# A routed FFN and shift-gate kernel: the last segment computed densely, gathers that add in the DMA, and new places for the interleaved work

## The chip, the cores and the metric

One core of one Trainium2 chip runs one program. The metric is device microseconds (us) of one execution, lower is better. Instruction queues named here: PE (TensorE matmul; PEld its weight loads), DVE (VectorE), ACT (ScalarE), POOL (GpSimd) and SP (SyncE, which only issues DMAs here).

## The reference

Four sequences of 1024 tokens by 128 features, f32. With LN the layer norm:

```python
x = x + 0.5 * ffn(LN(x))                       # first FFN
x = x + mix(LN(x), gate_W, value_W, gamma, beta)
x = x + 0.5 * ffn(LN(x))                       # second FFN, same weights
# ffn: logits = t @ router_w.T ; top 2 of 8 experts, softmax over the two
#      sum over the two of  weight * ( gelu(t @ w1[e]) @ w2[e] ),  w1[e] 128x256, w2[e] 256x128
# mix: v = x @ value_W.T ; 9 gates sigmoid(x @ gate_W.T), shifts 0,-32,-16,-4,-1,1,4,16,32
#      out = sum_s gate_s * roll(v, -s) ; LN(out) * gamma + beta
```

## The kernel before, in words

There are eight FFN calls (two layers by four sequences), called segments 0 to 7; segment n works on sequence n % 4. The residual `x_res` of all four sequences stays in SBUF. Between segment s and segment s+4 lies the mix of sequence s.

Segment 0 is **dense**: 16 rounds (8 experts by 2 halves of the tokens), each with `dense_up` (L441), the gelu of `dense_gelu` (L574), `dense_down` (L449) and `dense_add` (L739), which multiplies by the token's weight for that expert (zero for most) and adds into `x_res`.

Segments 1 to 7 are **routed**. DVE makes the normed rows (`norm`), chooses two experts per token (`choose`, L681) and gives each choice a row number in a list sorted by expert (`places`, L703; its output `slot` is written at L718). POOL then scatters the rows to DRAM (`scatter`, L901: 16 indirect DMAs of 128 rows). SP loads the sorted rows back (`load_rows`, L274) and the experts' first weights, two DMAs for a pair of tiles (`load_w1`, L282). PE works through 12 pairs of tiles (23 tiles): `turn_rows` (transposes), `up`, `down`; ACT copies the transposes, does the gelu and copies the result to `y` (`copy_y`, L522); SP stores `y` to DRAM (`store_y`, L293). POOL gathers both result rows of each token into a buffer `g` (`gather`, L914: 16 indirect DMAs), and DVE multiplies by the gate weight and adds into `x_res` (`combine`, L750).

The **mix** of a sequence is `norm2` on DVE, its transposes, 20 PE products (`mix_unit`, units 0 to 19), tanh on ACT, nine `gate` calls on DVE (L774), transposes back (`turn_mixed`), then `out_stats` and `out_add` on DVE (the latter adds beta over all 1024 columns, L800).

Every engine's order is written by hand. `(n, q)` means pair q of segment n: `ROUTER_AT`, `RANK_AT`, `NORM2_AT`, `MIXED_AT`, `UNITS_AT` (L53 to L62) say after which pair PE and ACT do the routing, ranking, transposes and products of other sequences; `LOAD_AT` (L64) says where in SP's queue `load_rows` stands; `MOVES` (L66) is POOL's order of scatters ("to") and gatherings ("from"). The DVE order is the list at L817 to L897. Each queue is in order: what stands behind a waiting instruction waits too. `store_y(n, 0)` waits for the gathers of segment n-2 (L296 to L298), because `ys` in DRAM has two copies.

Of the kernel before, what the change touches and what calls it, by code (L numbers as in the profile page):

```python
# [19 lines left out]
def macaron_program(nc, x_in, gate_W, value_W, gamma, beta, router_w, w1, w2, out):  # L20
# [13 lines left out]
    NSEG = 2 * BATCH  # L34
# [3 lines left out]
    CT = 2 * PAIRS // CHUNKS  # L38
    NU, ND, NTB, NY, NTH, NW = 3, 2, 2, 4, 6, 4
# [7 lines left out]
    ROUTER_IN = {0: 1, 7: 2}  # L47
    RANK_IN = {2: 1, 10: 2}
    MIXW_ROUNDS = (range(0, 4), range(4, 8), range(8, U))
    MIXW_IN = {8: 0, 9: 1, 10: 2}  # L50
# [8 lines left out]
    UNITS_AT = {0: {(1, 3): 4, (1, 4): 3, (1, 5): 3, (1, 6): 2, (1, 7): 2, (1, 8): 2, (1, 9): 2, (1, 10): 2}}  # L59
    UNITS_AT[1] = {(3, 0): 4, (3, 1): 2, (3, 2): 2, (3, 3): 2, (3, 4): 2, (3, 5): 2, (3, 6): 2, (3, 7): 2, (3, 8): 2}  # L60
    UNITS_AT[2] = {(4, 1): 4, (4, 2): 4, (4, 3): 4, (4, 4): 2, (4, 5): 2, (4, 6): 2, (4, 7): 2}
    UNITS_AT[3] = {(4, 10): 4, (4, 11): 4, **{(5, q): 2 for q in range(6)}}  # L62

    LOAD_AT = {(1, 7): 2, (2, 8): 3, (3, 9): 4, (4, 9): 5, (5, 9): 6, (6, 9): 7}  # L64

    MOVES = [("to", 1), ("to", 2), ("to", 3), ("from", 1), ("to", 4), ("from", 2)]  # L66
    for n in range(5, NSEG):
        MOVES += [("from", n - 2), ("to", n)]
    MOVES += [("from", NSEG - 2), ("from", NSEG - 1)]

    def units_at(n, q):

        for s, at in UNITS_AT.items():
            if (n, q) in at:
                before = sum(c for k, c in at.items() if k < (n, q))
                return s, range(before, before + at[n, q])
        return 0, range(0)

# [19 lines left out]
    xs = [nc.dram_tensor(f"xs{k}", (rows, D), F32, kind="Internal").ap() for k in range(2)]  # L98
# [4 lines left out]
    with ExitStack() as ctx:  # L103
# [18 lines left out]
        beta_b = sb("beta_b", [P, D])  # L122
# [3 lines left out]
        zeros = sb("zeros", [P, 4 * P])  # L126
# [5 lines left out]
        xn = sb("xn", [P, 2, TPS, D])  # L132
# [6 lines left out]
        xg = sb("xg", [P, 2, 2 * PAIRS, D])  # L139
# [3 lines left out]
        g = sb("g", [P, TOPK, TPS, D])  # L143
# [23 lines left out]
        wk = sb("wk", [P, RING, TOPK, TPS])  # L167
# [26 lines left out]
        s_gath = [sem(f"rows_gathered_{k}") for k in range(GROUPS)]  # L194
# [3 lines left out]
        s_comb, s_xn2 = sem("combined"), sem("xn2_ready")  # L198
# [7 lines left out]
        def turn_uses():  # L206
            keys = [("router", 0), ("route", 0, 0), ("route", 0, 1)]
            for i in range(NDENSE):
                if i in ROUTER_IN:
                    keys += [("route", ROUTER_IN[i], k) for k in range(2)]  # L210
                if i in MIXW_IN:
                    keys.append(("mixw", MIXW_IN[i]))
            for n in range(1, NSEG):
                keys += [("x", pair_of(n, 0)), ("x", pair_of(n, 1))]
                for q in range(PAIRS):
# [6 lines left out]
                    if (n, q) in ROUTER_AT:  # L222
                        keys += [("route", ROUTER_AT[n, q], k) for k in range(2)]
            return {key: i for i, key in enumerate(keys)}

        def product_uses():
            keys = [("dense", i, k) for i in range(NDENSE) for k in range(FH)]
            for n in range(1, NSEG):
                keys.append(("up", pair_of(n, 0)))
                for q in range(PAIRS):  # L230
                    if q + 1 < PAIRS:
                        keys.append(("up", pair_of(n, q + 1)))
                    s, units = units_at(n, q)
                    keys += [("mix", s, i) for i in units]
            return {key: i for i, key in enumerate(keys)}
# [5 lines left out]
        turn_at, product_at = turn_uses(), product_uses()  # L241
        assert sum(k[0] == "mix" for k in product_at) == 2 * U * BATCH

# [3 lines left out]
        def _(sp):  # L247
            def clear(k):
                for c in range(0, TILES, 4):
                    w = min(4, TILES - c)  # L250
                    sp.dma_start(xs_tiles[k][:, c:c + w, :],
                                 zeros[:, 0:w * D].rearrange("p (n d) -> p n d", d=D)).then_inc(s_xs0[k], 16)
# [50 lines left out]
            def store_out(n):  # L303
                for k in range(GROUPS):
                    sp.wait_ge(s_comb, (n - 1) * GROUPS + k + 1)
                    w = slice(seq_of(n) * TPS + k * TG, seq_of(n) * TPS + (k + 1) * TG)
                    sp.dma_start(out_tiles[:, w, :], x_res[:, w, :]).then_inc(s_out, 16)

# [3 lines left out]
            for n in range(1, NSEG):  # L312
# [7 lines left out]
                if n - 1 >= BATCH:  # L320
                    store_out(n - 1)
            store_out(NSEG - 1)
            sp.wait_ge(s_out, 16 * GROUPS * BATCH)

        @block.tensor
        def _(pe):
# [14 lines left out]

            def turn_rows(G):
# [7 lines left out]
                for t in range(tiles_of(G)):  # L350
                    i = pe.transpose(bank[:, t * P:(t + 1) * P], xg[:, n % 2, 2 * q + t, :], ident[:])  # L351
# [13 lines left out]
            def down(G):  # L365
                pe.wait_ge(s_uread, product_at["up", G] + 1)
                if G >= ND:
                    pe.wait_ge(s_yread, G - ND + 1)
                else:
                    pe.wait_ge(s_dread, NDENSE)  # L370
                for t in range(tiles_of(G)):
                    for k in range(FH):
                        i = pe.matmul(ps_d[:, G % ND, t * D:(t + 1) * D], hT[:, G % 2, t, k, :],  # L373
# [5 lines left out]
            def turn_norm(n):  # L379
                for k in range(2):  # L380
                    pe.wait_ge(s_xn, 2 * n + k + 1)
                    bank = turn_bank(("route", n, k))
                    for j in range(HT):
                        i = pe.transpose(bank[:, j * P:(j + 1) * P], xn[:, n % 2, k * HT + j, :], ident[:])
                    i.then_inc(s_turned, 1)

            def router(n):
                if n:
                    pe.wait_ge(s_cnt, n)
                src = xnT if n else xd  # L390
                for k in range(2):
                    pe.wait_ge(s_tevac, turn_at["route", n, k] + 1)
                    for j in range(HT):
                        i = pe.matmul(logits[:, k * HT + j, :], src[:, k, j * P:(j + 1) * P], rtT[:], start=True, stop=True)
                i.then_inc(s_lgt, 1)

            def rank(n):
                pe.wait_ge(s_cnt, n + 1)
# [37 lines left out]
            pe.wait_ge(s_ident, 1)  # L436
            pe.wait_ge(s_rt, 16)
            pe.transpose(turn_bank(("router", 0))[:, 0:E], rt_raw[:], ident[0:E, 0:E]).then_inc(s_turned, 1)
            def dense_up(i):
                half, e = divmod(i, E)  # L440
                if i == 0:  # L441
                    pe.wait_ge(s_w1d, 16)
                for k in range(FH):
# [3 lines left out]
            def dense_down(i):  # L447
                half, e = divmod(i, E)
                pe.wait_ge(s_uread, product_at["dense", i, FH - 1] + 1)  # L449
                if i >= ND:  # L450
                    pe.wait_ge(s_dread, i - ND + 1)
                elif i == 0:
                    pe.wait_ge(s_w, 16 * FH)
                for j in range(HT):
# [507 lines left out]
```

## Time and profile before

| | us |
|---|---|
| median of 3 runs | 487.56 |
| lowest, highest | 483.98, 487.89 |
| span of the profiled execution (first to last instruction) | 481.9 |

No time around the span is given for the profiled execution itself; the three runs lie 2.1 to 6.0 us above its span, the median 5.7. In the rows further down, a timeline row is: start, duration, engine, line, operation, output<-inputs, shape, count, and in brackets how long the engine had been idle and what released it. A windows row gives each engine's busy time in that stretch, then the mean granted TensorE clock, the DMA share and GB/s.

### The profile page before, as it was taken

How to read it: one execution, taken by the hardware profiler on the slowest of the kernel's cores; microseconds unless marked ns; L12 is line 12 of the kernel's file. 1: busy time of each engine (PE TensorE's matmuls, PEld its weight loads, DVE VectorE, ACT ScalarE, POOL GpSimd, SP SyncE). 2: the span in 40 equal slices, each digit the busy share in tenths (PEclk: the TensorE clock that was granted, in tenths of full speed). 3: DMA queues.
4: the chain of work that ended last, by engine and by line, in shares of the span. 5: the costliest groups of instructions: out<-in, count | busy, mean ns of one | idle time of the engine just before them, and what ended most of it. 6: DMA issues, size and time to landing. Idle time of an engine off the chain costs nothing. (4 is left out here: it accounts for less than half of the span.)

```text
span 481.9 us, 8829 instructions
## 1 busy us (share of the span) xinstructions
PE 363.4 (75%) x2224; PEld 289.1 (60%) x2224; DVE 297.5 (62%) x1114; ACT 186.0 (39%) x418; POOL 223.3 (46%) x232
## 2 busy tenths in 40 slices
PE   1999999989988849998699924999675983088600
PEld 1767676866768736776656724577564973087500
DVE  6837555756789582567699699996979350002222
ACT  1422333364664224655365611655422341033300
POOL 0005703720477605776273074076760777227374
PEclk9989899998999887999799976999975898589955
DMA  8932240231866574356733232634518573667522
GB/s 242 318 106 83 88 131 18 85 115 49 230 187 166 153 213 137 99 151 181 216 91 109 76 95 80 186 105 127 161 61 253 149 199 98 166 175 212 164 65 65
DMA packets 91838, 67.56 MB, mean 140 GB/s; under 512 B 7688, under 2 KB 88208, under 8 KB 91792
## 3 DMA queue, kind: packets, MB, share of 16 engines
q1 hardware_dynamic: 84624, 52.32, 38.0%
q0 software_dynamic: 7168, 14.69, 11.0%
q8 instruction: 21, 0.34, 0.3%
q14 instruction: 25, 0.20, 0.1%
HBM read 43.98 MB, written 23.00 MB: 139 GB/s over the span
## 5 line engine op out<-in xcount | busy, mean ns | idle before, releaser
L910 POOL DMA_INDIRECT xs<-xn,slot x112 | 110.8, 989 | 153.6 <-DVE slot L718 121.3
L922 POOL DMA_INDIRECT g<-ys,slot x112 | 111.4, 994 | 98.8 <-issue 73.8
L361 PE MATMUL ps_u<-xT,w1s 128*128 128x128 f32 x644 | 95.7, 296 | 6.1 <-ACT xT L504 4.5
L361 PEld LDWEIGHTS ps_u<-xT,w1s 128*128 128x128 f32 x644 | 87.8, 211 | 9.5 <-issue 5.0
L373 PE MATMUL ps_d<-w2s,hT 128*128 x644 | 89.3, 284 | 0.0
L520 ACT ACTIVATE hT<-ps_u 128x512 f32<-128x512 f32 x84 | 48.7, 580 | 103.0 <-PE ps_d L373 89.3
L755 DVE SCALAR_TENSOR_TENSOR x_res<-g,wk,x_res 128x128 f32<-128x128 f32 x112 | 33.5, 349 | 86.2 <-DMA g<-ys,slot 85.2
L373 PEld LDWEIGHTS ps_d<-w2s,hT 128*128 128x128 f32 x644 | 82.5, 200 | 2.4 <-issue 2.1
L425 PE MATMUL ps_u<-xm,mixT 128*128 128x512 f32 x160 | 76.9, 612 | 1.6 <-ACT xm L504 1.6
L351 PE MATMUL ps_t<-ident,xg 128*128 128x128 f32 x161 | 36.6, 309 | 39.1 <-issue 33.5
L351 PEld LDWEIGHTS ps_t<-ident,xg 128*128 128x128 f32 x161 | 21.1, 156 | 58.6 <-issue 49.0
L569 ACT ACTIVATE th<-ps_u 128x512 f32<-128x512 f32 x72 | 43.0, 597 | 21.4 <-PE ps_u L425 21.3
L504 ACT ACTIVATE xT<-ps_t 128x256 f32<-128x256 f32 x84 | 31.5, 374 | 46.9 <-PE ps_t L351 46.5
L781 DVE SCALAR_TENSOR_TENSOR prod<-th,v_pad 128x1024 f32<-128x1024 f32 x32 | 39.4, 1230 | 13.5 <-ACT th L569 12.9
L425 PEld LDWEIGHTS ps_u<-xm,mixT 128*128 128x128 f32 x160 | 29.0, 198 | 26.7 <-issue 23.1
L784 DVE TENSOR_TENSOR acc<-acc,prod 128x1024 f32<-128x1024 f32 x32 | 39.2, 1225 | 1.1
L456 PEld LDWEIGHTS ps_d<-w2s,hd 128*128 128x128 f32 x256 | 31.7, 196 | 8.3 <-issue 7.3
L746 DVE SCALAR_TENSOR_TENSOR x_res<-ps_d,w_all,x_res 128x128 f32<-128x128 f32 x64 | 18.0, 344 | 28.8 <-PE ps_d L456 28.4
L445 PE MATMUL ps_u<-xd,w1d 128*128 128x512 f32 x64 | 35.4, 685 | 0.0
L579 ACT ACTIVATE hd<-ps_u 128x512 f32<-128x512 f32 x32 | 19.1, 597 | 38.1 <-PE ps_u L445 38.1
L527 ACT ACTIVATE y<-ps_d 128x256 f32<-128x256 f32 x84 | 31.1, 370 | 6.5 <-PE ps_d L373 6.5
L456 PE MATMUL ps_d<-w2s,hd 128*128 128x128 f32 x256 | 31.5, 278 | 0.0
(91 smaller groups left out, 305.3 us busy)
## 6 DMA issues: line engine op xcount, KB each, us to landing
w1s<-in_L_ffn_w_dram SPq DMA_DIRECT2D x161, 128.0 KB
ys<-y SPq DMA_DIRECT2D x35, 256.0 KB
xg<-xs SPq DMA_DIRECT2D x7, 768.0 KB, 5.1
xg<-xs SPq DMA_DIRECT2D x7, 704.0 KB, 7.1
xs<-zeros SPq DMA_DIRECT2D x10, 256.0 KB, 4.1
x_res<-in_L_attn_x_dram SPq DMA_DIRECT2D x4, 512.0 KB, 5.2
out_dram<-x_res SPq DMA_DIRECT2D x16, 128.0 KB
xs<-xn,slot POOLq DMA_INDIRECT x112
```

What stands on the lines that cost most here:

```text
L351: i = pe.transpose(bank[:, t * P:(t + 1) * P], xg[:, n % 2, 2 * q + t, :], ident[:])
L361: i = pe.matmul(bank[:, c:c + P], w1s[:, G % NW, t, k * P:(k + 1) * P], xT[:, G % 2, t * P:(t + 1) * P], start=True, stop=True)
L373: i = pe.matmul(ps_d[:, G % ND, t * D:(t + 1) * D], hT[:, G % 2, t, k, :], w2s[:, bass.ds(held[G][t], 1), k * D:(k + 1) * D], start=(k == ...
L425: pe.matmul(bank, mixT[:, u, :], xm[:, k, :], start=True, stop=True).then_inc(s_u, 1)
L445: pe.matmul(bank, w1d[:, e, k * P:(k + 1) * P], xd[:, half, :], start=True, stop=True).then_inc(s_u, 1)
L456: t = pe.matmul(ps_d[:, i % ND, j * D:(j + 1) * D], hd[:, i % 2, k, j * P:(j + 1) * P], w2s[:, e, k * D:(k + 1) * D], start=(k == 0), stop ...
L520: act.activation(hT[:, G % 2, 0:w, :, :], ps_u[:, n % NU, 0:w * FF], ACT.Gelu).then_inc(s_uread, 1)
L569: act.activation(th[:, (NS * s + u - 1) % NTH, k * HALF:(k + 1) * HALF], bank, ACT.Tanh, scale=0.5).then_inc(s_uread, 1)
L781: dve.scalar_tensor_tensor(to, t, 1.0, vs, ALU.add, ALU.mult).then_inc(s_gate, 1)
L784: t = dve.tensor_tensor(acc[:], acc[:], prod[:, u % 2, :], ALU.add)
L910: pool.indirect_dma_start(out=xs[n % 2], out_offset=bass.IndirectOffsetOnAxis(ap=slot[:, n % RING, k, j:j + 1], axis=0), in_=xn[:, n % 2, ...
L922: pool.indirect_dma_start(out=g[:, k, j, :], out_offset=None, in_=ys[n % 2], in_offset=bass.IndirectOffsetOnAxis(ap=slot[:, n % RING, k, j ...
```

## The change

Segment 7 is no longer routed: it gets the 16 dense rounds, all behind the last pair of segment 6 (`ROUNDS_AT` is empty, so `LATE` holds all of them). The gathers add into `x_res` in the DMA; the gate weight travels as column 129 of each scattered row and ACT applies it as the scale of `copy_y`; since the two choices of a token carry different weights, POOL first copies the normed rows to a second buffer. Beta is added by a POOL DMA. The reciprocal root is done in two steps (one of higher order) in place of three. All places, and the DVE and POOL orders, are new.

```diff
-    NSEG = 2 * BATCH
+    NSEG = 2 * BATCH - 1
+    TAIL = NSEG
+    W = D + 1
...
-    ROUTER_AT = {(1, 4): 3, (2, 6): 4, (4, 4): 5, (5, 2): 6, (6, 1): 7}
-    RANK_AT = {(1, 6): 3, (2, 11): 4, (4, 6): 5, (5, 4): 6, (6, 3): 7}
-    NORM2_AT = {(1, 3): 0, (3, 0): 1, (4, 1): 2, (4, 10): 3}
-    MIXED_AT = {(2, 0): 0, (4, 0): 1, (4, 9): 2, (5, 8): 3}
+    ROUTE_AT = {(1, 4): (3, 0), (1, 5): (3, 1), (2, 5): (4, 0), (2, 6): (4, 1), (3, 11): (5, 0), (4, 0): (5, 1), (5, 1): (6, 0), (5, 2): (6, 1), (6, 0): (7, 0), (6, 1): (7, 1)}
+    RANK_AT = {(1, 7): 3, (2, 7): 4, (4, 0): 5, (5, 2): 6}
+    NORM2_AT = {(1, 2): 0, (2, 9): 1, (4, 0): 2, (4, 10): 3}
+    MIXED_AT = {(2, 0): 0, (3, 6): 1, (4, 10): 2, (5, 8): 3}
+    UNITS_AT[0] = {(1, 4): 4, (1, 5): 2, (1, 6): 3, (1, 7): 1, (1, 8): 3, (1, 9): 5, (1, 11): 2}
+    UNITS_AT[1] = {(2, 9): 2, (2, 10): 2, (3, 0): 2, (3, 2): 5, (3, 3): 7, (3, 4): 2}
+    UNITS_AT[2] = {(4, 0): 3, (4, 1): 3, (4, 2): 1, (4, 3): 5, (4, 5): 4, (4, 6): 4}
+    UNITS_AT[3] = {(4, 10): 3, (5, 0): 3, (5, 1): 2, (5, 2): 5, (5, 3): 2, (5, 4): 2, (5, 5): 2, (5, 7): 1}
+    ROUNDS_AT = {}
+    LOAD_AT = {(1, 2): 2, (2, 8): 3, (3, 7): 4, (4, 11): 5, (5, 9): 6}
+    MOVES = [("to", 1), ("to", 2), ("to", 3), ("beta", 0), ("from", 1), ("beta", 1), ("to", 4), ("from", 2), ("from", 3), ("to", 5), ("beta", 2), ("beta", 3), ("to", 6), ("from", 4), ("from", 5), ("from", 6)]
...
             def copy_y(G):
-                act.activation(y[:, G % NY, 0:w, :], ps_d[:, G % ND, 0:w * D], ACT.Copy).then_inc(s_yread, 1)
+                for t in range(tiles_of(G)):
+                    i = act.activation(y[:, G % NY, t, :], bank[:, t * D:(t + 1) * D], ACT.Copy,
+                                       scale=xg[:, n % 2, 2 * q + t, D:W])
+                i.then_inc(s_yread, 1)
...
             def places(n):
+                dve.tensor_scalar(xn[:, n % 2, 0, :, D:W]..., top[:, 5, :], 0.25, 0.25, ALU.mult, ALU.add)
+                dve.wait_ge(s_dup, 16 * n)
+                dve.tensor_scalar(xn[:, n % 2, 1, :, D:W]..., top[:, 5, :], -0.25, 0.25, ALU.mult, ALU.add)
                 dve.tensor_copy(slot[:, n % RING, :, :], slot_f[:]).then_inc(s_slot, 1)
...
             def out_add(s):
-                link(dve.tensor_tensor(x_seq(s), x_seq(s), beta_b[:]..., ALU.add))
+                dve.wait_ge(s_beta[s], 16)
...
             def norm2(s):
-                    dve.wait_ge(s_comb, GROUPS * s)
+                        dve.wait_ge(s_gath[1][c], 16 * TG * s)
...
             def scatter(n):
+                pool.wait_ge(s_xn, 2 * n + 2)
+                pool.dma_start(xn[:, n % 2, 1, :, 0:D], xn[:, n % 2, 0, :, 0:D]).then_inc(s_dup, 16)
                 pool.wait_ge(s_slot, n)
...
             def gather(n):
+                for k in range(TOPK):
+                    for c in range(GROUPS):
+                        if k:
+                            pool.wait_ge(s_gath[0][c], 16 * TG * n)
+                        for j in range(c * TG, (c + 1) * TG):
                             pool.indirect_dma_start(
-                                out=g[:, k, j, :], out_offset=None, in_=ys[n % 2],
+                                out=x_res[:, seq_of(n) * TPS + j, :], out_offset=None, in_=ys[n % 2],
+                                compute_op=ALU.add).then_inc(s_gath[k][c], 16)
+            def add_beta(s):
+                pool.wait_ge(s_xn2, 2 * s + 2)
+                pool.dma_start(x_seq(s), beta_b[:], accum_op=ALU.add).then_inc(s_beta[s], 16)
...
-            for i in range(NDENSE):
+            dense_add(0)
+            dense_add(1)
+            dense_add(2)
+            choose(1)
...
+            out_stats(1)
+            out_add(1)
+            norm(5)
+            norm2(2)
+            choose(5)
+            gate(2, 1)
+            gate(2, 2)
+            places(5)
...
+            norm2(3)
+            out_stats(2)
+            out_add(2)
+            norm(6)
```

The head also changes: SP issues the dense `w1` before the second sequence, and in segment 0 the routing of segments 1 and 2 is done in halves (`ROUTE_IN`). `weigh_all` and `dense_add` are used again for segment 7, `combine` is gone, and `load_rows` waits for the last `copy_y` of segment n-2 (the weight column is read there).

## Rows read from the trace of the kernel before

**Rows 1.** The page, busy time of each engine, share of the span, instructions.

```profile
PE 363.4 (75%) x2224; PEld 289.1 (60%) x2224; DVE 297.5 (62%) x1114; ACT 186.0 (39%) x418; POOL 223.3 (46%) x232
```

**Rows 2.** Windows: one stretch in segments 4 and 5.

```profile
232.00:304.00 72.00, 54.75 (x299) 41.68 (x300) 64.34 (x240) 30.86 (x68) 32.38 (x32) 0.84 0.39 111
```

**Rows 3.** PE timeline: start of segment 6, its last products, start of segment 7.

```profile
366.60 0.68 PE L351 MATMUL ps_t<-ident,xg 128*128 128x128 f32 x2 [8.65 <-issue]
...
399.62 2.76 PE L373 MATMUL ps_d<-w2s,hT 128*128 x20
420.84 0.68 PE L351 MATMUL ps_t<-ident,xg 128*128 128x128 f32 x2 [18.45 <-issue]
```

**Rows 4.** The chain that ended last: start, duration, what.

```profile
412.20 2.24 DMA xs<-xn,slot
...
414.46 4.88 DMA xg<-xs
```

**Rows 5.** PE timeline, segment 0: the first products of two rounds, two apart.

```profile
75.43 1.88 PE L445 MATMUL ps_u<-xd,w1d 128*128 128x512 f32 x4
...
82.43 1.88 PE L445 MATMUL ps_u<-xd,w1d 128*128 128x512 f32 x4
```

**Rows 6.** PE timeline: successive pairs, alone (first two), with two units (last two).

```profile
149.64 0.43 PE L351 MATMUL ps_t<-ident,xg 128*128 128x128 f32 x2
...
151.81 0.43 PE L351 MATMUL ps_t<-ident,xg 128*128 128x128 f32 x2
...
192.58 0.39 PE L351 MATMUL ps_t<-ident,xg 128*128 128x128 f32 x2
...
196.31 0.38 PE L351 MATMUL ps_t<-ident,xg 128*128 128x128 f32 x2
```

**Rows 7.** POOL timeline: first scatters of segments 5 and 6, last gather of all.

```profile
275.95 1.00 POOL L910 DMA_INDIRECT xs<-xn,slot  x1 [17.55 <-DVE slot L718]
...
338.40 1.00 POOL L910 DMA_INDIRECT xs<-xn,slot  x1 [2.97 <-DVE slot L718]
...
475.47 0.94 POOL L922 DMA_INDIRECT g<-ys,slot  x1 [0.30 <-issue]
```

**Rows 8.** SP timeline, segment 7: weight issues of successive two pairs.

```profile
429.18 3.70 SPq L291 DMA_DIRECT2D w1s<-in_L_ffn_w_dram  x4
...
434.24 3.86 SPq L291 DMA_DIRECT2D w1s<-in_L_ffn_w_dram  x4
```

**Rows 9.** DVE timeline: norm, two gates, choose, gate; places, gate; out_stats, out_add, norm, combine.

```profile
314.64 1.65 DVE L637 BATCH_NORM_STATS2 stats<-x_res 128x6 f32<-128x128 f32 x8
...
321.40 1.22 DVE L781 SCALAR_TENSOR_TENSOR prod<-th,v_pad 128x1024 f32<-128x1024 f32 x1
...
326.44 0.22 DVE L687 TENSOR_REDUCE top<-ps_r 128x8 f32<-128x64 f32 x1
...
329.64 1.22 DVE L781 SCALAR_TENSOR_TENSOR prod<-th,v_pad 128x1024 f32<-128x1024 f32 x1
...
335.44 0.29 DVE L706 TENSOR_TENSOR_SCAN incl<-carry,ps_r 128x64 f32<-128x64 f32 x1 [3.32 <-PE ps_r L403]
...
339.13 1.23 DVE L781 SCALAR_TENSOR_TENSOR prod<-th,v_pad 128x1024 f32<-128x1024 f32 x1
...
351.86 1.65 DVE L637 BATCH_NORM_STATS2 stats<-o_mix 128x6 f32<-128x128 f32 x8 [2.69 <-ACT o_mix L504]
...
358.62 1.22 DVE L800 TENSOR_TENSOR x_res<-x_res,beta_b 128x1024 f32<-128x1024 f32 x1
...
362.10 1.65 DVE L637 BATCH_NORM_STATS2 stats<-x_res 128x6 f32<-128x128 f32 x8
...
365.95 0.17 DVE L652 SCALAR_TENSOR_TENSOR rstd<-newton,rstd 128x8 f32<-128x8 f32 x1
366.15 0.17 DVE L650 TENSOR_TENSOR newton<-rstd 128x8 f32<-128x8 f32 x1
...
368.81 4.78 DVE L755 SCALAR_TENSOR_TENSOR x_res<-g,wk,x_res 128x128 f32<-128x128 f32 x16
```

More of the change, by code:

```diff
@@ L77, in units_at, with rounds_at @@
         return 0, range(0)
+    def rounds_at(n, q):
+        before = NDENSE + sum(c for k, c in ROUNDS_AT.items() if k < (n, q))
+        return range(before, before + ROUNDS_AT.get((n, q), 0))
+    LATE = range(NDENSE + sum(ROUNDS_AT.values()), 2 * NDENSE)
     def pair_of(n, q):
@@ L97, in macaron_program @@
     rows = TILES * P
-    xs = [nc.dram_tensor(f"xs{k}", (rows, D), F32, kind="Internal").ap() for k in range(2)]
+    xs = [nc.dram_tensor(f"xs{k}", (rows, W), F32, kind="Internal").ap() for k in range(2)]
     ys = [nc.dram_tensor(f"ys{k}", (rows, D), F32, kind="Internal").ap() for k in range(2)]
@@ L377, in down, with turn_norm, router @@
                 del held[G]
[L379 to L388, printed above, removed]
-                    pe.wait_ge(s_cnt, n)
[L390 to L395, printed above, removed]
+            def turn_norm(n, k):
+                pe.wait_ge(s_xn, 2 * n + k + 1)
+                bank = turn_bank(("route", n, k))
+                for j in range(HT):
+                    i = pe.transpose(bank[:, j * P:(j + 1) * P], xn[:, n % 2, 0, k * HT + j, 0:D], ident[:])
+                i.then_inc(s_turned, 1)
+            ranked = set()
+            def router(n, k):
+                if n and k == 0:
+                    pe.wait_ge(s_cnt, n)
+                if n - 1 in ranked:
+                    pe.wait_ge(s_slot, n - 1)
+                src = xnT if n % TAIL else xd
+                pe.wait_ge(s_tevac, turn_at["route", n, k] + 1)
+                for j in range(HT):
+                    i = pe.matmul(logits[:, k * HT + j, :], src[:, k, j * P:(j + 1) * P], rtT[:], start=True, stop=True)
+                if k:
+                    i.then_inc(s_lgt, 1)
             def rank(n):
+                ranked.add(n)
                 pe.wait_ge(s_cnt, n + 1)
@@ L495, in _ @@
                         mix_unit(s, i)
+                    for i in rounds_at(n, q):
+                        dense_up(i)
+                        if i > NDENSE:
+                            dense_down(i - 1)
                     if (n, q) in RANK_AT:
@@ L498, in _ @@
                 down(pair_of(n, PAIRS - 1))
+            for i in LATE:
+                dense_up(i)
+                if i > NDENSE:
+                    dense_down(i - 1)
+            dense_down(2 * NDENSE - 1)
         @block.scalar
@@ L851, in _ @@
             norm(4)
-            combine_all(1)
+            choose(4)
             norm2(1)
-            choose(4)
+            gate(1, 1)
             places(4)
-            for u in range(1, U):
-                gate(1, u)
-            combine_all(2)
-            norm2(2)
+            gate(1, 2)
+            gate(1, 3)
+            gate(1, 4)
+            gate(1, 5)
+            gate(1, 6)
+            gate(1, 7)
+            gate(1, 8)
+            gate(1, 9)
             out_stats(1)
             out_add(1)
+            norm(5)
+            norm2(2)
+            choose(5)
             gate(2, 1)
-            norm(5)
             gate(2, 2)
+            places(5)
             gate(2, 3)
-            choose(5)
             gate(2, 4)
-            places(5)
-            for u in range(5, U):
-                gate(2, u)
-            combine_all(3)
+            gate(2, 5)
+            gate(2, 6)
+            gate(2, 7)
+            gate(2, 8)
+            gate(2, 9)
             norm2(3)
@@ L876, in _ @@
             out_add(2)
+            norm(6)
             gate(3, 1)
             gate(3, 2)
-            norm(6)
+            choose(6)
             gate(3, 3)
+            places(6)
             gate(3, 4)
-            choose(6)
             gate(3, 5)
-            places(6)
-            for u in range(6, U):
-                gate(3, u)
+            gate(3, 6)
+            gate(3, 7)
+            gate(3, 8)
+            gate(3, 9)
             out_stats(3)
@@ L891, in _ @@
             norm(7)
-            combine_all(4)
             choose(7)
-            places(7)
-            combine_all(5)
-            combine_all(6)
-            combine_all(7)
+            weigh_all(7)
+            dense_add(16)
+            dense_add(17)
+            dense_add(18)
+            dense_add(19)
+            dense_add(20)
+            dense_add(21)
+            dense_add(22)
+            dense_add(23)
+            dense_add(24)
+            dense_add(25)
+            dense_add(26)
+            dense_add(27)
+            dense_add(28)
+            dense_add(29)
+            dense_add(30)
+            dense_add(31)
         @block.gpsimd
```

319 lines of the change are left out of this document (176 added, 143 removed).

## The prediction

> **What bounds the kernel now.** I read the page first: no engine is busy throughout, PE 75%, DVE 62%, POOL 46% of the span [rows 1]. So the time is set by what waits for what, and the next views are PE's timeline and the chain of waits. PE stands still 8.65 us before segment 6 and 18.45 us before segment 7 [rows 3]. The chain shows why: POOL's scatter, 2.24 us for its last rows to land, 4.88 us to load them back, and only then the segment's first transposes [rows 4]. A scatter starts when DVE has written `slot`: 275.95 for segment 5, 338.40 for segment 6, after POOL had idled [rows 7]. DVE is late because it is nearly full in between: in 232 to 304 it works 64.34 of 72 us, PE 54.75 [rows 2]. After the last product of segment 6, at 402.4 (399.62 + 2.76), 79.5 us follow to the end at 481.9: the wait, segment 7, its 16 gathers and the last adds.
>
> **Prices.** A dense round is 3.50 us ((82.43 - 75.43)/2) [rows 5]. A routed pair is 2.17 us alone and 3.73 with two units, so a unit is 0.8 [rows 6]. SP needs 5.06 us for the weights and store of two pairs, 2.53 a pair [rows 8]; a segment without units runs at that pace, not at PE's. A gather is 0.94 and 0.30 of issue [rows 7], 16 make 20 us; a scatter costs the same within 0.3 us. On DVE [rows 9]: norm 6.76, gate 2.52, choose 3.20, places 3.69, out_stats with out_add 10.24 (beta in it 1.22), combine 4.78.
>
> **The change, part by part.**
>
> *The tail.* The 18.45 us wait, 29 us of segment 7 and its gathers go. 16 rounds come behind segment 6: 16 x 3.50 = 56. Their inputs (`choose(7)`, `weigh_all`, the transposes at (6,0) and (6,1)) lie inside segment 6. Four adds (1.2, a quarter of a combine [rows 9]) and a store (2.2, as the rows of rows 4) follow: 59.5 to 60.5, I take 60.5. The gathers of 5 and 6, 40 us of POOL, lie under the 56. Against 79.5 this alone is -19.
>
> *DVE.* Each mixed sequence loses a combine (4.78) and the beta add (1.22). The reciprocal root has two steps fewer, 0.20 each [rows 9], so a norm is 6.36 and out_stats with out_add 8.6. Two small writes of the weight add 0.3 to places (4.0).
>
> *The row copy and beta by DMA.* The trace has no such DMA. Each has 8 times the rows of one indirect DMA. From below: POOL 0.94, landed 2.24 later. From above: eight times the POOL time, 7.5, and the landing, 10 in all. I take 2 us on POOL and 8 to landing, towards the upper end, since the data is that of eight scatters. Both ends stay in the range. What is queued behind: on POOL the scatter or gathering after it; on DVE, in `places`, the wait for the copy stands ahead of `slot`, and every gate behind it; in `out_add` the wait for beta holds DVE too.
>
> *The adding gathers.* Not in the trace either. From below 0.94, as the plain one writes as many bytes; from above twice, 1.88, if the second operand costs POOL as much as the first. I take 0.94, the nearest row; the other end is the rival on the other side.
>
> *Rows of 129 and the split `copy_y`.* The scatter and load rows [rows 4] are for 512 bytes, now 516. I take them unchanged; a load half as long again would be +2.4 at the start of segments 5 and 6, and the latter is covered by the hold on `store_y` below. Two small ACT copies for one large lie beside PE and SP work: 0, at worst 0.4 a pair where ACT is late.
>
> *The walk* (us from the start, with the prices above; position (n,0) takes 3.5, the segment's first transposes and products in it). Segment 0 ends at 86.4: its last two `dense_down` ended near 87.7 [rows 5], and routing in halves with the earlier w1 load takes 0 to 3 off, I take 1.5. The last add ends at 87.5 and norm2(0) at 93.9, as PE comes to (1,2): no stall.
> - Segment 1 ends at 136.2 (12 pairs, 20 units, routing). slot(3) 122, so POOL scatters until 142.4. gate(0,9) ends at 138.5.
> - Segment 2: the beta DMA comes only behind that scatter, landing at 150.4, so out_add(0) ends at 152.6 and norm(4) at 158.9. PE is at (2,5) at 151 and waits 7 us for norm(4): the first new stall. from 1: 145 to 167.6 landed; norm2(1) 173.9, PE at (2,9) waits some 2. beta 1, then the row copy of 4, landing at 184.5: slot(4) 185. Segment 2 ends at 184.
> - Segment 3: its rows are there early (LOAD at (2,8)). Gates until 213.5, out_add(1) 224.9, norm(5) 231.2; PE reaches (3,11) at 225.7 and waits 4.5. End 233.3. That is no earlier than before: what the late routing cost has only been moved.
> - Segment 4: from 2 is done by 228; from 3 runs 237 to 257, and only then POOL issues the row copy of 5, landing at 265. DVE has reached places(5) at 251.8 and waits 13 us there. slot(5) 265.3, against 275.6 before (POOL's first scatter less its issue [rows 7]): 10 us won. Gates until 284.4, norm2(3) 290.7, norm(6) 305.6. PE waits at (4,10) for both; the segment ends at 297.6, and segment 5 starts at once.
> - Segment 5: choose(6) at 312.7, slot(6) 321.2 against 338.1: 17 won. PE is done at 345. Scatter to 341.6, landed 343.8, rows loaded at 350.2 (4.88 and 1.5).
> - Segment 6 starts at 350.2, against 366.60: -16. `store_y(6,0)` now waits for from 4, which stands behind to 6: 341.6 + 20 + 2.5 = 364.2. SP is held with six pairs' weights loaded, then gives pair 6 at 369 and 2.53 a pair: end at 384.5, 18 before the 402.4.
>
> Sum: 384.5 + 60.5 = 445, of which -19 is the tail and -18 the middle. Against the span 481.9 that is -37. What lies around a span is 5.7 us by the median: 450.7, rounded to 451.
>
> **Rivals.**
>
> *Adding gathers cost POOL twice (slower than before).* At 0.94 more each, 16 gathers are 15 us longer. from 1 is directly on the path (+15, norm2(1) waits for it); from 2 then pushes from 3 (+5 beside its 10 us of slack) and from 3 itself delays the row copy of 5 (+15); from 4 holds `store_y(6,0)` (+15). 445 + 50 = 495, with 5.7 some 501. It decides from 0.75 us more a gather: three times 16 x 0.75 = 36 gives the 37 back. For it: nothing in the trace shows an add in a DMA, and each of the three gatherings is waited for. Against it: scatter and gather, with different sides indexed, cost the same (1.00 and 0.94) [rows 7], which looks like a fixed price per instruction.
>
> *The copies are cheap.* Landed in 2.2 us, the beta of 0 no longer holds out_add(0) (-4), slot(4) comes 6 earlier, slot(5) 6 earlier: with overlap some -14, 437. Against it: their bytes are those of eight scatters.
>
> *The tail doesn't pay.* If the dense rounds ran as the whole of segment 0 did, with its routing in between, they would not take 3.50; but in the tail only adds stand beside them. Even half a us more a round is +8 and stays in the first case.
>
> **How the numbers follow.** Forecast (440 to 462): 0.48. Copies cheap (under 440): 0.13. Copies or gathers dear (462 to 482.7): 0.24. All given back (within 1%): 0.05. Gathers twice as dear (over 492.4): 0.10. One per cent, 4.9 us, is about what a measurement of this kernel tells from no change. So faster 0.85, same 0.05, slower 0.10. The range 434 to 482 leaves out 0.15 above and about 0.06 below. The forecast's own range is 440 to 462.
>
> **What would show it.** The dense tail: from segment 6's last routed product to the last dense one 56 us, and no wait over 5 us on PE after it. DVE waiting some 10 us in places(5) for the row copy, and PE 5 to 7 us for norm(4) at (2,5) and norm(5) at (3,11). POOL cadence of an adding gather 1.24; at 1.6 or more my middle is wrong, at 2.2 the sign. SP's `store_y(6,0)` waiting for from 4. slot(5) near 265, slot(6) near 321; if they come no earlier than 275 and 338, only the tail's 19 us are left, 469 in all.

## The result, and the profile after

The changed kernel takes 487.83 us (median of 20 runs), the kernel before 484.75 in runs beside it: ratio 1.0078, 95% interval 1.0053 to 1.0103. It is slower by a little under one per cent, some 4 us; 451 had been forecast. The profiled execution has a span of 486.2 us, against 481.9 before and 445 in the walk.

Line numbers in a row are those of the kernel of its own run. From the page of the changed kernel: busy time, the two dearest groups on POOL, and the DMA issues that are new or changed (the last number is us from issue to landing).

```profile
PE 399.3 (82%) x2333; PEld 310.5 (64%) x2333; DVE 270.4 (56%) x1020; ACT 208.2 (43%) x480; POOL 256.8 (53%) x210
...
L1007 POOL DMA_INDIRECT x_res<-ys,slot x96 | 151.1, 1574 | 34.0 <-issue 29.0
L995 POOL DMA_INDIRECT xs<-xn,slot x96 | 94.9, 988 | 116.3 <-DVE slot L784 88.9
...
xn<-xn POOLq DMA_DIRECT2D x6, 512.0 KB, 5.3
xs<-zeros SPq DMA_DIRECT2D x10, 258.0 KB, 8.2
...
x_res<-beta_b POOLq DMA_DIRECT2D x4, 512.0 KB, 6.1
```

Against [rows 1] DVE's share fell and POOL's rose, although POOL issues 96 gathers and not 112. The reason stands in the first group: a gather that adds takes POOL 1.57 us in the mean, where a scatter of the same size still takes 0.99.

POOL's timeline after: first gathers of segment 1; the copy of segment 5's rows; first scatters of segments 5 and 6; first gather of segment 6.

```profile
144.45 1.61 POOL L1007 DMA_INDIRECT x_res<-ys,slot  x1 [0.30 <-issue]
146.37 1.53 POOL L1007 DMA_INDIRECT x_res<-ys,slot  x1 [0.30 <-issue]
...
276.44 1.59 POOL L986 DMA_DIRECT2D xn<-xn  x1
...
281.79 1.06 POOL L995 DMA_INDIRECT xs<-xn,slot  x1 [3.76 <-DVE slot L784]
...
344.72 1.04 POOL L995 DMA_INDIRECT xs<-xn,slot  x1 [22.00 <-DVE slot L784]
...
429.51 1.54 POOL L1007 DMA_INDIRECT x_res<-ys,slot  x1 [5.09 <-DMA ys<-y]
```

The scatters of segments 5 and 6 start at 281.8 and 344.7, six us later than the 275.95 and 338.40 of [rows 7]; the walk had 265 and 321. So the middle lost time where it was to gain 17.

DVE's timeline after: first instructions of norm2(2), of the second weight column in places(5), and of choose(6), with the waits ahead of them.

```profile
248.12 1.64 DVE L696 BATCH_NORM_STATS2 stats<-x_res 128x6 f32<-128x128 f32 x8 [10.23 <-DMA x_res<-ys,slot]
...
281.26 0.17 DVE L783 TENSOR_SCALAR xn<-top 128x8 f32<-128x8 f32 x1 [6.60 <-DMA xn<-xn]
...
335.90 0.23 DVE L749 TENSOR_REDUCE top<-ps_r 128x8 f32<-128x64 f32 x1 [8.53 <-PE ps_r L431]
```

DVE, nearly full before [rows 2], now waits: 10.2 us for the last adding gather of segment 2, 6.6 for the row copy, 8.5 for PE's logits.

The chain of waits after (start, us, what): the landing of an adding gather, and the last dense products.

```profile
172.19 3.30 DMA x_res<-ys,slot
...
478.75 3.59 PE ps_d L494 x32
```

PE's timeline after, segment 6: its first transposes, its longest wait, its last routed products.

```profile
373.33 0.68 PE L388 MATMUL ps_t<-ident,xg 128*128 128x128 f32 x2 [4.59 <-issue]
...
401.20 2.05 PE L398 MATMUL ps_u<-xT,w1s 128*128 128x128 f32 x8 [8.63 <-issue]
...
423.27 3.00 PE L408 MATMUL ps_d<-w2s,hT 128*128 x20
```

SP's timeline after, over the same stretch.

```profile
372.82 3.65 SPq L311 DMA_DIRECT2D w1s<-in_L_ffn_w_dram  x4
376.51 0.43 SPq L321 DMA_DIRECT2D ys<-y  x1
385.88 11.08 SPq L327 DMA_DIRECT2D out_dram<-x_res  x4
397.72 4.02 SPq L311 DMA_DIRECT2D w1s<-in_L_ffn_w_dram  x4
```

Segment 6 takes 53 us (373.3 to 426.3), 36 before [rows 3]. In the middle of it SP, which also issues the weights, stands in `store_out(4)`, whose four stores wait for the gathers of segment 4 one group after another until 397; only then the next weights go out, and PE, out of weights, waits 8.63.

### The profile page after: what moved, and what is told of

It is laid out like the page before. It is cut to its first block, busy times and chain, and to the rows that moved or that the text cites. A ratio compares the mean times of both kernels' runs of the same rounds, so it can differ in the third digit from the quotient of the medians.

```text
span 486.2 us, 8745 instructions
## 1 busy us (share of the span) xinstructions
PE 399.3 (82%) x2333; PEld 310.5 (64%) x2333; DVE 270.4 (56%) x1020; ACT 208.2 (43%) x480; POOL 256.8 (53%) x210
## 4 chain that ended last, share of the span: by engine, by line
PE 53%; POOL 19%; issue 10%; DVE 6%; DMA 6%; ACT 4%; SPq 1%; DVEq 0%; ACTq 0%; POOLq 0%
PE ps_d L494 12%; PE ps_u L483 12%; POOL x_res L1007 10%; POOL xs L995 9%; PE ps_u L464 8%; PE ps_u L398 7%; PE ps_d L408 6%; DMA xg<-xs 3%; PE ps_r L431 3%; PE ps_t L388 3%; DMA x_res<-ys,slot 1%; ACT y L581 1%; PE ps_t L418 1%; ACT xnT L556 1%; DVE stats L696 1%
## 5 line engine op out<-in xcount | busy, mean ns | idle before, releaser
L1007 POOL DMA_INDIRECT x_res<-ys,slot x96 | 151.1, 1574 | 34.0 <-issue 29.0
L995 POOL DMA_INDIRECT xs<-xn,slot x96 | 94.9, 988 | 116.3 <-DVE slot L784 88.9
L398 PE MATMUL ps_u<-xT,w1s 128*128 128x128 f32 x552 | 85.5, 305 | 19.3 <-issue 16.1
L811 DVE SCALAR_TENSOR_TENSOR x_res<-ps_d,w_all,x_res 128x128 f32<-128x128 f32 x128 | 36.0, 344 | 78.7 <-PE ps_d L494 78.4
L494 PEld LDWEIGHTS ps_d<-w2s,hd 128*128 128x128 f32 x512 | 62.0, 192 | 14.4 <-issue 14.3
L633 ACT ACTIVATE hd<-ps_u 128x512 f32<-128x512 f32 x64 | 38.2, 597 | 65.1 <-PE ps_u L483 62.9
L494 PE MATMUL ps_d<-w2s,hd 128*128 128x128 f32 x512 | 62.2, 275 | 0.0
L483 PE MATMUL ps_u<-xd,w1d 128*128 128x512 f32 x128 | 61.5, 605 | 0.0
L581 ACT ACTIVATE y<-ps_d,xg 128x128 f32<-128x128 f32 x138 | 42.9, 366 | 3.8 <-PE ps_d L408 3.7
L483 PEld LDWEIGHTS ps_u<-xd,w1d 128*128 128x128 f32 x128 | 22.3, 194 | 16.4 <-issue 16.3
```

Source lines behind the costliest of these rows:

```text
L398: i = pe.matmul(bank[:, c:c + P], w1s[:, G % NW, t, k * P:(k + 1) * P], xT[:, G % 2, t * P:(t + 1) * P], start=True, stop=True)
L483: pe.matmul(bank, w1d[:, e, k * P:(k + 1) * P], xd[:, half, :], start=True, stop=True).then_inc(s_u, 1)
L494: t = pe.matmul(bank[:, j * D:(j + 1) * D], hd[:, i % 2, k, j * P:(j + 1) * P], w2s[:, e, k * D:(k + 1) * D], start=(k == 0), stop=(k == F ...
L581: i = act.activation(y[:, G % NY, t, :], bank[:, t * D:(t + 1) * D], ACT.Copy, scale=xg[:, n % 2, 2 * q + t, D:W])
L995: pool.indirect_dma_start(out=xs[n % 2], out_offset=bass.IndirectOffsetOnAxis(ap=slot[:, n % RING, k, j:j + 1], axis=0), in_=xn[:, n % 2, ...
L1007: pool.indirect_dma_start(out=x_res[:, seq_of(n) * TPS + j, :], out_offset=None, in_=ys[n % 2], in_offset=bass.IndirectOffsetOnAxis(ap=slo ...
```

## The experiments

Ratios are to the kernel before in the same batch of runs, with a 95% interval. Differences between two experiments are taken from their ratios. The code blocks show the lines that matter; `...` stands for the rest.

**1. Gathers that write instead of add** (`a_plain`; the gathered sequences lose their residual).

```
-  ..., compute_op=ALU.add).then_inc(s_gath[k][c], 16)
+  ...).then_inc(s_gath[k][c], 16)
```

> The changed kernel with its gathers writing instead of adding (the residual of the gathered sequences is lost; the same number of rows, DMAs and waits). Theory: the price of the adding gather (1.84 us from one to the next, 1.24 for a plain one) is what ate the middle; then 16 gathers take 20 us again, slot(6) comes near 325 instead of 344.3, segment 6 ends near 390 and the span is 445 to 458. Rival (the new places and the copies lose the time themselves): the span stays at 472 or more.

Measured: 469.14 us, ratio 0.9669 (0.9566 to 0.9773). The add in the DMA costs some 20 us of the whole (1.0078 less 0.9669, times 484.75). The page's POOL group of this kernel (one row of the lines of POOL):

```profile
L1007 POOL DMA_INDIRECT x_res<-ys,slot x96 | 91.8, 956 | 56.7 <-issue 28.6 <-DMA ys<-y 28.0
```

The same 96 gathers take 59 us less of POOL, 0.62 each. POOL's timeline of this kernel, first gather of segment 3 and first scatter of segment 5:

```profile
244.62 0.94 POOL L1007 DMA_INDIRECT x_res<-ys,slot  x1 [14.65 <-DMA ys<-y]
...
269.74 1.03 POOL L995 DMA_INDIRECT xs<-xn,slot  x1 [3.80 <-DVE slot L784]
```

PE's timeline of this kernel, segment 6's first transposes and last routed products:

```profile
364.14 0.69 PE L388 MATMUL ps_t<-ident,xg 128*128 128x128 f32 x2 [5.97 <-issue]
...
403.21 3.01 PE L408 MATMUL ps_d<-w2s,hT 128*128 x20
```

POOL now waits 14.65 us for segment 3's last rows; in the changed kernel it went from scatter 4 through both gatherings without a pause (193.58 to 277) and was the bound there. But 466.2 of span is still 21 above the walk's 445, and it lies between the two ranges that I had given (to 458, and from 472): the add is only a part of what went wrong. The rest shows in this kernel's timelines of PE, DVE and POOL: segment 5's first transposes (its rows had landed at 302.8, the load having taken 8.83 us); the second half of the routing of 6; the wait of choose(6); the first scatter of 6.

```profile
304.45 0.64 PE L388 MATMUL ps_t<-ident,xg 128*128 128x128 f32 x2 [3.89 <-issue]
...
323.80 0.60 PE L418 MATMUL ps_t<-ident,xn 128*128 128x128 f32 x4
325.81 1.03 PE L431 MATMUL ps_r<-rtT,xnT 128*128 128x8 f32 x8 [1.40 <-ACT xnT L556]
...
326.94 0.23 DVE L749 TENSOR_REDUCE top<-ps_r 128x8 f32<-128x64 f32 x1 [10.32 <-PE ps_r L431]
...
335.76 1.04 POOL L995 DMA_INDIRECT xs<-xn,slot  x1 [25.35 <-DVE slot L784]
```

DVE has nothing to do for 10.32 us before choose(6): it waits for PE's logits.

**2. The add alone, in the kernel before** (`b_before_add`; the gathers add into the buffer, cleared once, so later sequences also carry earlier rows).

```
+  pool.memset(g[:], 0.0)
...
-  ).then_inc(s_gath[c], 16)
+  compute_op=ALU.add).then_inc(s_gath[c], 16)
```

> The kernel before with its gathers adding into g instead of writing it (g cleared once at the start, so it piles up rows of earlier segments; all else as before). Theory: each gather costs 1.84 from one to the next there too, and landing goes from 2.5 to about 3.3; gatherings that are waited for are 10 us longer, those of segments 1, 3 or 4, and the last: together 25 to 40 us slower than before. Rival (the price shows only where POOL contends with the new copies): cadence 1.24 to 1.4, time within 1% of before.

Measured: 532.54 us, ratio 1.1017 (1.0943 to 1.1091), more than either theory had. POOL's lines:

```profile
L922 POOL DMA_INDIRECT g<-ys,slot x112 | 182.8, 1632 | 83.6 <-issue 69.0 <-DMA ys<-y 14.2 <-DVE x_res L755 0.3
```

1.63 us a gather with other destinations, other rows and the old places: the price belongs to the add, not to the rest of the change. POOL has 71 us more to do than before (182.8 for 111.4), and the time grew by 49. That most of it lies on the path fits POOL's order, in which most gatherings stand between two scatters, but it was not followed through the trace; the granted clock was also lower, 0.847 in the mean of the run for 0.882.

**3. The dense tail alone** (`c_before_tail`: the kernel before with segment 7 as 16 dense rounds behind segment 6; nothing else of the change).

```
-    NSEG = 2 * BATCH
+    NSEG = 2 * BATCH - 1
...
+            for i in range(NDENSE, 2 * NDENSE):
+                dense_up(i)
...
```

> The kernel before with the dense tail alone: segment 7 as 16 dense rounds behind segment 6, everything else as before (plain gathers, combine and beta on DVE, old places). Theory: segment 6 ends near 402 as before, 56 us of rounds and 4 behind: span 460 to 466, 16 to 22 us under before. Rival (the tail gives nothing by itself, since what is ahead of it lengthens): span 475 or more.

Measured: 463.38 us, ratio 0.9557 (0.9490 to 0.9624): 21 us less, where the forecast's term was 19.

**4. The gathering of segment 4 ahead of scatter 6** (`d_from4_first`: only the order on POOL, with the row copy of 6 between its two halves).

```
-    ..., ("to", 6), ("from", 4), ("from", 5), ("from", 6)]
+    ..., ("first", 4), ("copy", 6), ("second", 4), ("rows", 6), ("from", 5), ("from", 6)]
```

> The changed kernel with the gathering of segment 4 put ahead of the scatter of segment 6 (its first half, then the row copy of 6, then its second half, then the scatter), in the 38 us in which POOL idles there. Theory: SP is held in segment 6 by that gathering until 397; moved, slot(6) and the scatter come at most 3 us later, SP is no longer held, and segment 6 takes some 32 instead of 53 us: span 464 to 470. Rival (the hold costs nothing since DVE's norm(7) and routing are as late): span 480 or more.

Measured: 488.42 us, ratio 1.0102 (1.0046 to 1.0157): no gain, as the rival had it. POOL's timeline, first gather of segment 4 and first scatter of 6:

```profile
320.51 1.62 POOL L1013 DMA_INDIRECT x_res<-ys,slot  x1 [10.97 <-DMA ys<-y]
...
354.91 1.70 POOL L1001 DMA_INDIRECT xs<-xn,slot  x1 [0.30 <-issue]
```

SP's hold in segment 6 went, but the gathering could only start at 320.5, when segment 4's last `y` had landed, and at 1.84 us a gather, with the row copy in between, it kept POOL until 354.6: the scatter of 6 came 10 us later (354.9 for 344.7), where I had allowed 3. One wait was exchanged for the other.

**5. The adds on DVE** (`e_dve_adds`: gathers write to a buffer, DVE adds it to the residual; all else of the change is kept).

```
-  out=x_res[:, seq_of(n) * TPS + j, :], ..., compute_op=ALU.add
+  out=g[:, k, j, :], ...
...
+  dve.tensor_tensor(x_res[:, w, :], x_res[:, w, :], g[:, k, c * TG:(c + 1) * TG, :], ALU.add).then_inc(s_comb, 1)
```

> The changed kernel with its gathers writing to a buffer again and DVE adding the two halves of each token's result into the residual (16 adds of 128x128 pairs in groups, some 2.5 us a sequence); nothing is left out. If the add in the DMA is what the forecast mis-sized (POOL's 0.94 against 1.54), this keeps nearly all of what plain gathers gave, 469.1: 467 to 474. If the gathers were slow in the changed kernel for another reason (traffic of the weight column's rows, places), it stays at 483 to 490.

Measured: 464.45 us, ratio 0.9547 (0.9449 to 0.9645), a little under the 467 to 474 expected. DVE's group of the adds:

```profile
L823 DVE TENSOR_TENSOR x_res<-x_res,g 128x256 f32<-128x256 f32 x48 | 17.0, 417 | 7.4 <-DMA g<-ys,slot 7.4
```

17 us of DVE for six sequences replace 59 us of POOL, and the kernel is some 26 us faster than the changed one (1.0078 less 0.9547). With experiment 3 this divides the change: tail 0.9557; tail with the weight column, row copy, beta DMA, shorter root, new places and plain adds on DVE 0.9547; and the adds in the DMA in place of DVE's 1.0078. The middle group is worth nothing that could be measured (each interval is about 1% wide to either side), and the adds in the DMA cost 5.3%, some 26 us.

**6. No row copy** (`f_no_copy`: both choices scattered from one buffer, so the second choice carries the first one's weight).

```
-  pool.dma_start(xn[:, n % 2, 1, :, 0:D], xn[:, n % 2, 0, :, 0:D]).then_inc(s_dup, 16)
...
-  in_=xn[:, n % 2, k, j, :], in_offset=None
+  in_=xn[:, n % 2, 0, j, :], in_offset=None
```

> The changed kernel without POOL's copy of the normed rows: both choices are scattered from one buffer, so the second choice carries the first one's weight. If the copy costs what its waits show (6.6 us at places of segment 5, some 1 us of POOL for each of six), slot 5 comes 4 to 7 us earlier, and of that the next segments keep part: 481 to 486. If the copies' landing is what delays slot 5 and slot 6 as a whole (against the walk of the prediction they are 16 and 23 us late), 465 to 475. If POOL's gathers hold all that follows, 486 to 489.

Measured: 492.42 us, ratio 1.0139 (1.0059 to 1.0219), an interval that covers the changed kernel's 1.0078. No gain; the time lies above all three expected ranges. POOL's timeline, last gather of segment 3 and first scatter of segment 5:

```profile
281.65 2.66 POOL L1005 DMA_INDIRECT x_res<-ys,slot  x1 [0.30 <-issue]
284.61 1.70 POOL L993 DMA_INDIRECT xs<-xn,slot  x1 [0.30 <-issue]
```

The scatter now follows the gather at once: `slot` was ready, and POOL itself, still busy with the gatherings, sets the time. Its scatter of segment 3 had been 3 us late already (126.1 for 123.0), behind a stretch (100 to 120 us) with a granted clock of 0.83 where the changed kernel had 0.91, so what the copy alone is worth can't be read from this run more closely than that.

**7. The store of sequence 0 behind segment 6** (`g_out4_late`).

```
-                if n - 1 >= BATCH:
-                    store_out(n - 1)
+                if n - 1 > BATCH:
+                    store_out(n - 2)
+                    store_out(n - 1)
```

> The changed kernel with the store of sequence 0 (segment 4) put behind the loop of segment 6 on SP, so that it holds no weights. If that hold is what PE waits for in segment 6 (up to 9 us at the first weights), 478 to 482. If the segment's other waits (routing of segment 7 in halves, the hold at the first store of y) take its place, 485 to 489.

Measured: 478.12 us, ratio 0.9847 (0.9770 to 0.9924): some 11 us below the changed kernel, by the ratios. PE's timeline, the wait that remains in segment 6 and the first dense products:

```profile
374.24 0.68 PE L389 MATMUL ps_t<-ident,xg 128*128 128x128 f32 x2 [5.76 <-issue]
...
402.68 2.04 PE L399 MATMUL ps_u<-xT,w1s 128*128 128x128 f32 x8 [4.92 <-issue]
...
420.22 3.60 PE L484 MATMUL ps_u<-xd,w1d 128*128 128x512 f32 x8
```

and SP's over the same stretch:

```profile
379.01 4.01 SPq L311 DMA_DIRECT2D w1s<-in_L_ffn_w_dram  x4
397.81 0.38 SPq L321 DMA_DIRECT2D ys<-y  x1
```

Segment 6 falls from 53 to 46 us. What is left is the hold that the forecast had named: SP stands before `store_y(6,0)` until the gathers of segment 4 have landed (397.8).

**8. Beta on DVE** (`h_beta_dve`).

```
-  dve.wait_ge(s_beta[s], 16)
+  link(dve.tensor_tensor(x_seq(s), x_seq(s), beta_b[:].unsqueeze(1).broadcast_to([P, TPS, D]), ALU.add))
```

> The changed kernel with beta added on DVE again (1.22 us each) in place of POOL's DMA. If the beta DMAs are what makes the load of segment 5's rows take 9.8 us beside them (PE waits 3.2 us there) and add POOL's 1 us ahead of each gathering, 480 to 485. If they are covered and DVE's 1.2 us is what counts, 487 to 490.

Measured: 487.17 us, ratio 1.0043 (0.9992 to 1.0093): not to be told from the changed kernel. The DMA issues of 285 to 320 us, first chunk of segment 5's rows, here:

```profile
xg<-xs SPq DMA_DIRECT2D x1, 774.0 KB, 5.9
```

The same view and stretch of the changed kernel:

```profile
x_res<-beta_b POOLq DMA_DIRECT2D x2, 512.0 KB, 7.6
xg<-xs SPq DMA_DIRECT2D x1, 774.0 KB, 9.8
```

The load lands in 5.9 us here and in 9.8 in the changed kernel. Whether the two beta DMAs beside it are the cause isn't settled: they stand in the same stretch in experiment 5 (issued at 291.2 and 298.8, the load at 296.6), and there the chunk landed in

```profile
xg<-xs SPq DMA_DIRECT2D x1, 774.0 KB, 5.0
```

(in experiment 6, with them, in 6.1; in experiment 1 in 8.8). Nor did the shorter load help: from scatter 5 to scatter 6 it is 59.8 us here for 62.9, but scatter 5 itself came later (284.6 for 281.8), with DVE's 1.22 us a sequence back in its line, and scatter 6 stands at 344.4 for 344.7.

**9 to 11. On top of the DVE adds.** `j_dve_adds_out4` joins the edits of 5 and 7. `m_rounds_in_6` adds the first change below to it; `n_route6_first` adds the others instead, which move mixing units and gates behind the choice for segment 6:

```
-    ROUNDS_AT = {}
+    ROUNDS_AT = {(6, 5): 1, (6, 7): 1, (6, 9): 1}
...
-    UNITS_AT[3] = {(4, 10): 3, (5, 0): 3, (5, 1): 2, (5, 2): 5, (5, 3): 2, (5, 4): 2, (5, 5): 2, (5, 7): 1}
+    UNITS_AT[3] = {(4, 10): 3, (5, 2): 5, (5, 3): 4, (5, 4): 3, (5, 5): 3, (5, 7): 2}
...
-            gate(3, 1)
-            gate(3, 2)
-            choose(6)
-            gate(3, 3)
-            places(6)
+            choose(6)
+            gate(3, 1)
+            places(6)
+            gate(3, 2)
+            gate(3, 3)
```

> The changed kernel with DVE adding the gathered rows (as in e_dve_adds) and the store of sequence 0 behind segment 6 on SP (as in g_out4_late); nothing left out. With DVE adds SP still holds 8.6 us at that store and segment 6 takes 41 us, where the segment behind the dense tail alone takes 35. If the two terms add, 464.5 falls by the hold less what is covered, 3 to 8: 456 to 461. If segment 6 is held by its rows and routing alone, 463 to 466.

> As j_dve_adds_out4, and three of the 16 dense rounds issued inside segment 6 (behind its pairs 5, 7 and 9) through the table that the change leaves empty. If PE has holes there (it was busy some 35 of 40 us), the three rounds of 3.5 us fill part of them: 2 to 6 below j_dve_adds_out4. If each round only pushes the pairs and the stores of y behind it, the same time within 2 us.

> As j_dve_adds_out4, with the routing of segment 6 ahead of mixing work: the five units of sequence 3 that PE and ACT do at (5,0) and (5,1) go behind (5,2), and DVE chooses for segment 6 ahead of its first gate. If those units and gates are what makes segment 6's slots late (choose waits 6.8 us for PE's second half there), the slots come 4 to 6 us earlier and the time falls by 3 to 6, to 459 to 462. If the rows of segment 5, loaded late, hold the routing, or the units moved back delay norm(7) and the tail instead, it stays at 463 to 467.

Measured: 464.99 us (ratio 0.9615, 0.9534 to 0.9696), 467.10 (0.9608, 0.9512 to 0.9703) and 467.02 (0.9632, 0.9547 to 0.9717). None can be told from experiment 5. So the SP hold is worth 11 us only while the gathers that it waits for are slow; with gathers of 0.94 nothing of it could be measured. For the routing, POOL's timeline shows what the move did. In `j_dve_adds_out4`, the copy of segment 6's rows (issued when norm(6) is done) and the first scatter of 6:

```profile
311.16 0.93 POOL L1001 DMA_DIRECT2D xn<-xn  x1 [13.84 <-DVE xn L720]
...
330.02 1.04 POOL L1010 DMA_INDIRECT xs<-xn,slot  x1 [17.93 <-DVE slot L786]
```

The same in `n_route6_first`:

```profile
314.09 0.93 POOL L1001 DMA_DIRECT2D xn<-xn  x1 [13.83 <-DVE xn L720]
...
332.69 1.04 POOL L1010 DMA_INDIRECT xs<-xn,slot  x1 [17.66 <-DVE slot L786]
```

18.9 us from norm to scatter and 18.6: the slots come no 4 to 6 us earlier. PE's timeline says why: segment 5's first transposes, the logits of the second half, and the five units between them and the ranking, in `j_dve_adds_out4`

```profile
302.55 0.44 PE L390 MATMUL ps_t<-ident,xg 128*128 128x128 f32 x2
...
320.07 1.03 PE L433 MATMUL ps_r<-rtT,xnT 128*128 128x8 f32 x8 [1.41 <-ACT xnT L558]
320.95 4.54 PE L466 MATMUL ps_u<-xm,mixT 128*128 128x512 f32 x10
```

and in `n_route6_first`

```profile
305.87 0.44 PE L390 MATMUL ps_t<-ident,xg 128*128 128x128 f32 x2 [0.27 <-issue]
...
320.49 1.84 PE L433 MATMUL ps_r<-rtT,xnT 128*128 128x8 f32 x8 [0.99 <-ACT xnT L558]
322.18 6.97 PE L466 MATMUL ps_u<-xm,mixT 128*128 128x512 f32 x10
```

The logits did come earlier after the segment's start, 16.5 us for 18.6. But without those units between them the granted clock fell to 0.50 in 317 to 322 (1.00 in `j_dve_adds_out4`, 314 to 321), the ranking behind the five units came 2.4 us later after the logits, and `places` waited 2.81 for it. So the units account for some of the delay, and the move lost what it won.

**12. Tail and shorter root** (`i_tail_root`: experiment 3 with the change's `inv_std`).

```
-                for _ in range(3):
-                    link(dve.tensor_tensor(sq, r, r, ALU.mult))
-                    ...
+                link(dve.scalar_tensor_tensor(sq, sq, -10.0 / 3.0, sq, ALU.add, ALU.mult))
+                link(dve.scalar_tensor_tensor(r, sq, 5.0, r, ALU.add, ALU.mult))
+                ...
```

> The kernel before with the dense tail and the shorter reciprocal root of the change (9 linked steps in place of 12); nothing left out. If the norms lie on the path (7 of them, some 0.4 us each with three steps of 0.20 fewer), 459 to 462; if they are covered, 462 to 465.

Measured: 461.58 us, ratio 0.9516 (0.9436 to 0.9597). It is the fastest of all, though its interval and that of the tail alone overlap. It is faster than both kernels: 22 us below the one before.

## Why the prediction was wrong

- **The tail: right.** From the last routed product of segment 6 (426.27) to the last dense one (478.75 + 3.59 = 482.34) it is 56.07 us; 56 was forecast, from 3.50 a round. Alone it gives 21 us (experiment 3) for 19.
- **The adding gathers: the step that failed.** I took 0.94, the nearest row, and the measured value is 1.54, with 0.30 between: 1.84 a gather, and 3.30 to land. The trace of before offered no row with an add in it; a price with bounds of 0.94 and 1.88 should have weighed more where three gatherings are waited for. The rival's own arithmetic gives, at 0.60 more, 3 x 16 x 0.60 = 29 us, and the measured price is 20 (experiment 1) to 26 (experiment 5). By the Trainium skill (DMA: Bandwidth & Descriptors, Rules for kernel authors) an accumulating DMA reads its destination before it writes; the runs agree that the add has a price, and put it at 1.64 times the plain gather, below the two times (1.88 us) of my upper bound. Whether that read is the cause was not tried.
- **The sign.** I said that the rival decides from 0.75 more. At 0.60, a cadence of 1.84 where I had put the change of sign at 2.2, it decided, because the middle's 18 us were not there to be given back: without the adds in the DMA the change is worth what the tail alone is worth (0.9547 and 0.9557).
- **Row copy and beta: their prices were too high, and neither decides.** POOL 1.1 and 0.96 us, not 2; landed in 5.3 and 6.1, not 8. DVE waited 6.6 in places(5), where 13 was forecast. Taking either out gave nothing that could be measured (experiments 6 and 8).
- **The walk through segments 4 and 5: wrong even at plain gathers.** In experiment 1, where gathers cost what I assumed, the scatter of 5 starts at 269.7 for 265.3 and that of 6 at 335.8 for 321.2. I let DVE's own line set choose(6), done at 312.7, so begun at 309.5; it begins at 326.9, when the logits of both halves, at (5,1) and (5,2) on PE, are there. Segment 5 started 6.9 us late (304.45 for 297.6): its rows landed at 302.8, since the scatter began 4.4 later and the load took 8.83 for 4.88. From that start to choose(6) it is 22.5 us where the walk has 11.9. My prices of pairs and units give some 12 for PE too, but they hold nothing for the routing itself, 3.0 to 3.1 us for each of two halves (323.80 to 326.84, with 1.40 of wait for ACT's copy). Some 4 more go with the granted clock, 0.72 in 304 to 316: in `j_dve_adds_out4`, at 1.00 in the same part, the way takes 18.6. Why the load was slow stays open (experiment 8). Of the other signs, PE waited 2.6 us for norm(4) at (2,5) in the changed kernel, where I had 5 to 7.
- **A number met by luck.** I wrote that without earlier slots only the tail's 19 us are left, 469 in all, and experiment 1 measured 469.1. But its slots did come earlier than before (269.4 and 335.5, for 275.6 and 338.1), its segment 6 ended 3.8 us later than before (406.2 for 402.4), and my sum held 5.7 us around the span. The runs show 1.7 to 1.8: 487.98 us with a span of 486.2 in the profiled execution, 467.93 with 466.2 in experiment 1. The 5.7 came of setting the span of one execution against the time of another, and 451 should have read 447.
- **Segment 6: right hold, wrong place.** I held SP at `store_y(6,0)`, with six pairs' weights out. But `store_out(4)` stands before it in SP's program and needs the same gathers, so PE ran dry after four pairs. In the changed kernel that is 11 us (experiment 7); with the adds on DVE and plain gathers, nothing that could be measured (experiment 9).

## What to carry to other kernels

The operation that moved into a DMA was not free here: price such a move by an experiment of its own before a schedule is built on it, above all when its queue is waited for several times in a row. In experiment 5, 17 us of adds on DVE replaced 59 us on POOL, which others waited for. A large change is best tried in parts: here one part carried the whole gain, one was neutral and one took it all back. What is late on one engine may be waiting for another: price every step of the chain (here the routing on PE), not only the engine that looked full. When a wait is moved onto a queue, read that queue's program in order; the first instruction that needs the late result holds everything behind it.

## What the runs showed that I had not expected

- An indirect gather of 128 rows that adds takes POOL 1.54 us and lands in 3.5 in the median, against 0.94 and 2.8 for one that writes (experiment 1; the mean on POOL is 0.99 for 112 gathers before, 1.57 for 96 after, 1.63 in experiment 2).
- A plain DMA of 512 KB issued by POOL takes 0.9 to 1.6 us there (the row copies), where a single indirect one of 64 KB takes 0.94, and lands in 5.3 us; the one of the same size that adds (beta) takes 0.88 to 1.01 and lands in 6.1. So only the gathers showed the add's price on POOL.
- On ACT, a 128-column copy with a scale per row takes 366 ns and a 256-column copy without one takes 378 (before): two small for one large doubled the copies' time per pair. No run took it out alone.
- The zero fill of 258 KB in rows of 516 bytes landed in 8.2 us, 256 KB in rows of 512 in 4.1 before; the loads of `x` beside it went from 5.2 to 9.2. Nothing was run to tell the rows' length from the traffic.
